# Node keys and edge counts of a graph kernel moved between SBUF and banks of PSUM

## The chip, the cores and the metric

The kernel runs on one core of a Trainium2 chip. The time is the device time in microseconds of one execution; smaller is better.

## What is computed

One graph layer (gated, with in- and out-neighbour means) and one mixture-of-experts layer, each added to its input.

```python
h = layernorm(x)                                  # x: 6250 nodes x 256
def conv(h, W, b, src, dst):                      # 100000 edges
    agg = segment_sum((h @ W.T + b)[src], dst)    # per receiving node
    cnt = segment_sum(ones, dst)
    return agg / max(cnt, 1)
inputs = concat(conv(h, W_in, b_in, src, dst), conv(h, W_out, b_out, dst, src))
gi, gh = inputs @ W_ih.T + b_ih, h @ W_hh.T + b_hh
r, z = sigmoid(gi_r + gh_r), sigmoid(gi_z + gh_z)
x = x + (1 - z) * h + z * tanh(gi_n + r * gh_n)
x = x + experts(layernorm(x))                     # router, best 2 of 6, three matmul layers each
```

## The kernel before

The nodes lie in 49 buckets of 128. Edges are sorted by receiving node, once for each direction, into tiles of 128 edges; four tiles are a batch (a *visit*), and a bucket needs five visits or so, the first and last of them often shared with its neighbours. The direction d = 0 (in) comes first, then d = 1 (out), then the experts.

**Gathering.** POOL issues, tile after tile, an indirect DMA that fetches 128 rows of the normalised nodes (fp16 high and low halves, 512 wide) from DRAM into a ring in SBUF (line 447). The ring has 16 tiles for the in-direction and 32 for the out-direction; POOL waits for slot_done before it takes a slot again. SyncE counts landed batches (line 535).

**Summing.** DVE makes, for each visit, four one-hot matrices: it compares the receivers of the edges (SBUF) with the node numbers of the bucket, `node_key` (SBUF, f32, two buckets' keys side by side), in one instruction of 128 x 512 elements (line 1121 for the in-direction, line 1440 for the out-direction). The key itself is a sum of a column count and the bucket's number (lines 1112 and 1428). PE (`bucket_sum`) clears the bucket's sum (line 1737) and count (line 1739), then multiplies each one-hot with the tile's rows (line 1754) and with a column of ones (line 1755), and ends the bucket with line 1767. Sums use banks 4 and 6 of PSUM, counts banks 5 and 7, by k: even and odd buckets in turn in the in-direction, always k = 0 in the out-direction.

```python
pe.wait_ge(S["evac_done"], j + (d * (BUCKETS + 1) + 1))
t.matmul(sums[k][:, :], zeros16[:, 0:P], zeros16[:], start=True, ...)
t.matmul(counts[k][:, 0:1], zeros16[:, 0:P], ones_col[:], start=True, ...)
```

**Reading the in-direction's means.** DVE waits for the bucket's end, reads the count (lines 1141 and 1142), takes the reciprocal (line 1145, `inv_ready`); ACT scales the high half (line 613), DVE adds the low half (line 1148), ACT stores the mean to DRAM. Beside this the second sort runs: in the first buckets rank products (lines 1659 and 1660) with copies on ACT and DVE, then in 41 buckets bursts of sort products (line 1678), each fed by DVE (lines 1022 and 1025) and ACT (line 621). A bucket's order on PE is: sort products, clearing, visits but the last, sort products, last visit.

**Out-direction.** The node tile's gates are computed in the same loop, two tiles a turn (`pair_body`, a *pair*). PE: bucket sum of tile 2q + 2, gate products (lines 1819 to 1821, with the transposes of line 1838 and 1840 between), transposes of the next tile, router, bucket sum of tile 2q + 3, gate products, list products, transposes. Banks 0 to 3 hold transposes, the reset and input gates, the new gate (`n_bank`, bank 2) and the router. DVE: count and reciprocal (lines 1242 to 1247), mean (line 1252), key of the next bucket (line 1428), low halves (lines 1261, 1264), layernorm, the next bucket's compares (line 1440), then the new gate's input from bank 2 (lines 1278 and 1280, which gives `pre_new_ready`), then line 1235 and the rest. The order on every engine is written out by hand; an engine runs its instructions in that order.

Of the kernel before, what the change touches and what calls it, by code (L numbers as in the profile page):

```python
# [13 lines left out]
F32 = mybir.dt.float32  # L14
# [9 lines left out]
P = 128  # L24
# [73 lines left out]
def gnn_moe_program(nc, x, edges, w, out, table, lists, means, routed):  # L98
    ctx = ExitStack()
    with ctx:  # L100
# [86 lines left out]
        first_row = carve("sort", [64], I32)  # L187
        ones16 = sb("ones16", [NB, P], F16)
        bucket_key = sb("bucket_key", [P, NB + 1], F32)
        node_key = sb("node_key", [P, 2, P], F32)  # L190

        decode_work = [carve("live", [NS], I32) for _ in range(3)]
        at["live"] = max(at["live"], LIVE + WIDE_RING * D)
# [139 lines left out]
        store_landed = [sem(f"store_landed{i}") for i in range(2)]  # L333
        rows_in = [[sem(f"rows_in{i}_{k}") for k in range(STREAMS)] for i in range(2)]
        N_CONSTS = 21
        sums, counts = (banks[4], banks[6]), (banks[5], banks[7])
        sort_hi, sort_lo = banks[0:2], banks[2:4]
        owners = (banks[4:6], banks[6:8])

# [542 lines left out]
        def _(v):  # L882
# [224 lines left out]
            def first_onehots(d, j, k):  # L1107

                v.sem_inc(S["turn"], 1)
                lo = v.value_load(first_batch[0:1, d, bass.ds(j, 1)], min_val=0, max_val=BATCHES - 1)  # L1110
                hi = v.value_load(first_batch[0:1, d, bass.ds(j + 1, 1)], min_val=0, max_val=BATCHES - 1)
                e.tensor_scalar(node_key[:, k, :], iota_cols[:, 0:P], bucket_key[:, bass.ds(j, 1)], None, ALU.add
                                ).then_inc(S["key_ready"], 1)
                v.wait_ge(S["key_ready"], j + (d * BUCKETS + 1))
                v.sem_inc(S["turn"], 1)

                def visit(b):
                    at_ = b + j
                    v.wait_ge(S["node_onehot_used"], at_ + (d * VISITS + 1))
                    v.sem_inc(S["turn"], 1)  # L1120
                    e.tensor_tensor(  # L1121
                        onehot_node[:, bass.ds((at_ + d * VISITS) % OH, 1), :, :].rearrange("p a s m -> p (a s) m"),
                        receiver[d][:, bass.ds(b * BATCH, BATCH)].rearrange("p (s o) -> p s o", o=1
                                                                            ).to_broadcast([P, BATCH, P]),
                        node_key[:, k:k + 1, :].to_broadcast([P, BATCH, P]),
                        ALU.is_equal).then_inc(S["node_onehot_ready"], 1)

                visit(lo)
                return lo, hi, visit
# [8 lines left out]
            def bucket_mean(d, j, k, dest):  # L1138

                v.wait_ge(S["bucket_done"], j + (d * BUCKETS + 1))  # L1140
                e.tensor_scalar(has_edge[:, bass.ds(j, 1)], counts[k][:, 0:1], 1.0, None, ALU.min)
                e.tensor_scalar(inv_count[:, 0:1], counts[k][:, 0:1], 1.0, LO_SCALE, ALU.max, ALU.mult
                                ).then_inc(S["inv_step"], 1)
                v.wait_ge(S["inv_step"], j + (d * BUCKETS + 1))
                e.reciprocal(inv_count[:, 1:2], inv_count[:, 0:1]).then_inc(S["inv_ready"], 1)
                v.wait_ge(S["inv_ready"], j + (d * BUCKETS + 1))
                v.wait_ge(S["hi_mean_ready"], j + (d * BUCKETS + 1))
                e.scalar_tensor_tensor(out=dest, in0=sums[k][:, D:2 * D], scalar=inv_count[:, 1:2],  # L1148
                                       in1=hi_mean[:], op0=ALU.mult, op1=ALU.add).then_inc(S["evac_done"], 1)
# [88 lines left out]
            def out_means(r, o):  # L1238

                j = r * 2 + o  # L1240
                v.wait_ge(S["bucket_done"], j + (BUCKETS + 1))
                e.tensor_scalar(inv_count[:, 0:1], counts[0][:, 0:1], 1.0, LO_SCALE, ALU.max, ALU.mult
                                ).then_inc(S["inv_step"], 1)
                e.tensor_scalar(flags[:, 0:2, 1:2], counts[0][:, 0:1].rearrange("p (a o) -> p a o", o=1).to_broadcast([P, 2, 1]),
                                1.0, None, ALU.min)
                v.wait_ge(S["inv_step"], j + (BUCKETS + 1))
                e.reciprocal(inv_count[:, 1:2], inv_count[:, 0:1]).then_inc(S["inv_ready"], 1)  # L1247
                e.tensor_copy(flags[:, 0:2, 0:1], has_edge[:, bass.ds(j, 1)].rearrange("p (a o) -> p a o", o=1
                                                                            ).to_broadcast([P, 2, 1])).then_inc(S["flags_ready"], 1)
                v.wait_ge(S["inv_ready"], j + (BUCKETS + 1))  # L1250
                v.wait_ge(S["hi_mean_ready"], j + (BUCKETS + 1))
                e.scalar_tensor_tensor(out=mean_b[:], in0=sums[0][:, D:2 * D], scalar=inv_count[:, 1:2],
                                       in1=hi_mean[:], op0=ALU.mult, op1=ALU.add).then_inc(S["evac_done"], 1)
# [171 lines left out]
                        for i in range(count)]  # L1425

            def next_key(j, k):
                e.tensor_scalar(node_key[:, k, :], iota_cols[:, 0:P], bucket_key[:, bass.ds(j, 1)], None, ALU.add
                                ).then_inc(S["key_ready"], 1)

            def node_onehots(j, k, lo, hi):
# [4 lines left out]
                def visit(b):  # L1436
                    at_ = b + j
                    v.wait_ge(S["node_onehot_used"], at_ + (VISITS + 1))
                    v.sem_inc(S["turn"], 1)
                    e.tensor_tensor(  # L1440
                        onehot_node[:, bass.ds((at_ + VISITS) % OH, 1), :, :].rearrange("p a s m -> p (a s) m"),
                        receiver[1][:, bass.ds(b * BATCH, BATCH)].rearrange("p (s o) -> p s o", o=1
                                                                            ).to_broadcast([P, BATCH, P]),
                        node_key[:, k:k + 1, :].to_broadcast([P, BATCH, P]),
                        ALU.is_equal).then_inc(S["node_onehot_ready"], 1)

                visit(lo)
# [152 lines left out]
        def _(pe):  # L1600
# [132 lines left out]
            def bucket_sum(d, j, k=0, ends=None, between=None):  # L1733
# [2 lines left out]
                pe.wait_ge(S["evac_done"], j + (d * (BUCKETS + 1) + 1))  # L1736
                t.matmul(sums[k][:, :], zeros16[:, 0:P], zeros16[:], start=True, stop=False,
                         skip_group_check=True)
                t.matmul(counts[k][:, 0:1], zeros16[:, 0:P], ones_col[:], start=True, stop=False,
                         skip_group_check=True)  # L1740

                def visit(b, frees):
# [8 lines left out]
                    for q in range(BATCH):  # L1751
                        oh = hots[:, bass.ds(buf, 1), q * P:q * P + P].rearrange("p a m -> p (a m)")
                        rows = batches[:, bass.ds(part, 1), q * 2 * D:(q + 1) * 2 * D].rearrange("p a m -> p (a m)")
                        summed = t.matmul(sums[k][:, :], oh, rows, start=False, stop=False, skip_group_check=True)  # L1754
                        ins = t.matmul(counts[k][:, 0:1], oh, ones_col[:], start=False, stop=False,  # L1755
                                       skip_group_check=True)
                        if q == BATCH - 1 and frees:
                            summed.then_inc(S["slot_done"], BATCH)
# [5 lines left out]
                if between is not None:  # L1764
                    between()
                visit(hi, False)
                t.matmul(counts[k][:, 0:1], zeros16[:, 0:P], ones_col[:], start=False, stop=True,
                         skip_group_check=True).then_inc(S["bucket_done"], 1)

            def rank_bucket(j, before, between):  # L1770
# [145 lines left out]
            def gate_products(r, o):  # L1916
# [3 lines left out]
                rz_products(r, o, 1)  # L1920
                n_products(r, o, 1)

            for o in range(2):
                turn_a(0, o)
                bucket_sum(1, o)
                if o == 0:
                    clear_list()
                gate_products(0, o)
# [152 lines left out]
```

## Time and profile before

| | us |
|---|---|
| median of 3 runs (lowest, highest) | 2994.25 (2994.16, 2998.76) |
| the profiled execution, its own time | 2996.77 |
| its span, first to last instruction | 2995.0 |
| PE busy | 2501.6 (84%) |
| POOL busy | 2125.4 (71%) |
| DVE busy | 1777.3 (59%) |
| ACT busy | 1259.9 (42%) |
| in-direction gathers on POOL | 477.0 to 1523.5 |
| out-direction gathers on POOL | 1523.5 to 2534.2 |
| mean granted clock of TensorE | 0.929 |

An engine's busy time does not include the time in which it waits, branches or issues. PE is TensorE, PEld its weight loads, DVE VectorE, ACT ScalarE, POOL GpSimd, SP SyncE (SPq its queue). Names of tiles stand as out<-in; `dense`, `live`, `over` and `sort` are regions of SBUF that several tiles share (the one-hots are `dense`, the in-direction's receivers `live`), `bank` is PSUM. A granted clock of 1.00 is 2.4 GHz, 0.50 is 1.2 GHz.

### The profile page before, as it was taken

To read this page: it belongs to the slowest core of one execution; us is meant where nothing else is said; L and a number is where in the kernel's file an instruction comes from. 1 tells how busy PE (TensorE), PEld (TensorE's weight loads), DVE (VectorE), ACT (ScalarE), POOL (GpSimd) and SP (SyncE) were. 2 spreads that over 40 slices of the span, in tenths; PEclk is the share of its full clock that TensorE was granted. 3 is DMA by queue.
4 is the path that set the end of the run, shared out by engine and by line. 5 is a ranking of instruction groups with operands and counts; after the bars stand their busy time and mean duration, and the time that the engine had idled before them with its cause. 6 is when DMAs were issued, how large, how long until landed. Compare 5 with 4: busy or idle time off the path is not lost. (4 is left out here: it accounts for less than half of the span.)

```text
span 2995.0 us, 61130 instructions
## 1 busy us (share of the span) xinstructions
PE 2501.6 (84%) x14573; PEld 1553.9 (52%) x14574; DVE 1777.3 (59%) x5446; ACT 1259.9 (42%) x1998; POOL 2125.4 (71%) x2083
## 2 busy tenths in 40 slices
PE   6899997669999998898858878888788888598995
PEld 2455553225545544454425555555555555377774
DVE  8877777775555555555446666666666766522221
ACT  7387771337667665666502112111112211144443
POOL 0377776776777777777777777777777776267775
PEclk9999999779999999999969999999999998699998
DMA  5011102344333333333344444444444443145543
GB/s 173 2 44 36 45 26 76 102 151 120 107 106 110 109 105 101 108 107 104 109 116 129 128 121 130 130 126 127 122 130 130 131 126 110 40 66 79 82 79 52
DMA packets 175616, 298.87 MB, mean 100 GB/s; under 512 B 49155, under 2 KB 120836, under 8 KB 175494
## 3 DMA queue, kind: packets, MB, share of 16 engines
q0 software_dynamic: 103936, 234.01, 30.1%
q10 hardware_dynamic: 49718, 41.41, 4.4%
q1 hardware_dynamic: 21840, 22.20, 2.3%
q14 instruction: 90, 0.74, 0.1%
q8 instruction: 32, 0.52, 0.1%
HBM read 255.56 MB, written 41.90 MB: 99 GB/s over the span
## 5 line engine op out<-in xcount | busy, mean ns | idle before, releaser
L447 POOL DMA_INDIRECT ring<-split_rows,live x782 | 793.9, 1015 | 265.3 <-issue 233.4
L447 POOL DMA_INDIRECT over<-split_rows,gather_row x782 | 771.3, 986 | 238.1 <-issue 231.4
L1678 PE MATMUL bank<-over,over 128*128 128x393 f16 x5248 | 905.7, 332 | 17.4 <-ACT over L621 13.7
L1678 PEld LDWEIGHTS bank<-over,over 128*128 128x128 f16 x5248 | 510.6, 98 | 389.3 <-ACT over L621 14.4
L621 ACT ACTIVATE over<-live,live 128x788 f16<-128x788 f16 x588 | 504.1, 938 | 252.2 <-PE bank L1678 182.0
L1754 PE MATMUL bank<-over,dense 128*128 x976 | 289.5, 399 | 150.3 <-SPq L535 75.2
L408 POOL DMA_INDIRECT list<-sort,sort x254 | 267.8, 1054 | 188.8 <-DVE sort L1006 106.3
L1754 PE MATMUL bank<-ring,dense 128*128 x976 | 290.2, 406 | 123.6 <-SPq L535 74.0
L1755 PE MATMUL bank<-ones_col,dense 128*128 128x1 f16 x1952 | 332.0, 170 | 0.0
L1022 DVE TENSOR_SCALAR over<-iota_cols,live,live 128x128 f32<-128x128 f16 x784 | 233.9, 351 | 140.1 <-PE bank L1678 140.1
L621 ACT ACTIVATE over<-live,sort 128x788 f16<-128x788 f16 x264 | 233.7, 942 | 79.9 <-PE bank L1678 73.6
L1754 PEld LDWEIGHTS bank<-over,dense 128*128 x976 | 98.3, 101 | 312.2 <-issue 230.3
L1754 PEld LDWEIGHTS bank<-ring,dense 128*128 x976 | 99.9, 102 | 275.2 <-issue 187.3
L2003 PE MATMUL bank<-over,over 128*128 128x256 f32 x864 | 207.3, 404 | 29.1 <-issue 27.4
L475 POOL DMA_INDIRECT out<-over,dense x108 | 174.7, 1618 | 77.3 <-issue 52.0
L613 ACT ACTIVATE hi_mean<-bank,inv_count 128x256 f32<-128x256 f32 x98 | 46.5, 474 | 432.4 <-DVE inv_count L1247 242.8
L1819 PE MATMUL bank<-dense,dense 128*128 128x256 f32 (+1 forms) x588 | 227.5, 387 | 0.0
L1121 DVE TENSOR_TENSOR dense<-live,node_key 128x512 f32 x244 | 169.3, 694 | 89.2 <-DVE dense L1148 40.5
L1022 DVE TENSOR_SCALAR over<-iota_cols,sort,sort 128x128 f32<-128x128 f16 x528 | 168.3, 343 | 86.8 <-PE bank L1678 86.0
L1820 PE MATMUL bank<-w_gate_low,dense 128*128 128x256 f32 (+1 forms) x588 | 212.0, 361 | 0.0
L1821 PE MATMUL bank<-dense,dense 128*128 128x256 f32 (+1 forms) x588 | 209.8, 357 | 0.0
L2003 PEld LDWEIGHTS bank<-over,over 128*128 128x128 f32 x864 | 175.2, 204 | 59.0 <-issue 32.3
(307 smaller groups left out, 3551.0 us busy)
## 6 DMA issues: line engine op xcount, KB each, us to landing
norm<-in_x SPq DMA_DIRECT2D x20, 640.0 KB
ring<-split_rows,live POOLq DMA_INDIRECT x782
over<-split_rows,gather_row POOLq DMA_INDIRECT x782, 2.7
split_rows<-over SPq DMA_DIRECT2D x10, 640.0 KB, 3.4
dense<-in_x ACTq DMA_DIRECT2D x50, 128.0 KB
dense<-in_edge_means ACTq DMA_DIRECT2D x50, 128.0 KB
out<-dense ACTq DMA_DIRECT2D x25, 256.0 KB, 2.5
routed_rows<-dense ACTq DMA_DIRECT2D x25, 256.0 KB
```

Of the source, the lines that this page charges most:

```text
L408: g.indirect_dma_start(out=lists[0][:], out_offset=bass.IndirectOffsetOnAxis(ap=list_at[:, t_:t_ + 1], axis=0), in_=payload[:, 0, t_:t_ + ...
L447: g.indirect_dma_start(out=rings[d][:, i % ring_slots[d], :], out_offset=None, in_=table[:], in_offset=bass.IndirectOffsetOnAxis(ap=gather ...
L475: g.indirect_dma_start(out=out[:], out_offset=bass.IndirectOffsetOnAxis(ap=token[:, 2 * i + h:2 * i + h + 1], axis=0), in_=result[:, i % S ...
L621: a.activation(out_, iota_half, ACT.Sign, scale=-1.0, bias=slot_of[d][:, bass.ds(t, 1)]).then_inc(S["column_ready"], 1)
L1022: ins = e.tensor_scalar(words, iota_cols[:, 0:P], row_of[d][:, bass.ds(t, 1)], pay_word[d][:, bass.ds(t, 1)], ALU.is_equal, ALU.mult)
L1678: ins = t.matmul(bank[h][:, 0:HS + 1], rows_(half), slots(h), start=False, stop=False, skip_group_check=True)
L1754: summed = t.matmul(sums[k][:, :], oh, rows, start=False, stop=False, skip_group_check=True)
L1755: ins = t.matmul(counts[k][:, 0:1], oh, ones_col[:], start=False, stop=False, skip_group_check=True)
L1819: t.matmul(o, a_hi, b_hi, start=first, stop=False, skip_group_check=True)
L1820: t.matmul(o, a_hi, b_lo, start=False, stop=False, skip_group_check=True)
L1821: return t.matmul(o, a_lo, b_hi, start=False, stop=last, skip_group_check=True)
L2003: ins = t.matmul(stream_bank[k][:, m * 2 * P:(m + 1) * 2 * P], w_stage[:, k, n_, c, m * P:m * P + P], right[:, k, c, :], start=(c == 0), s ...
```

## The change

- `node_key` leaves SBUF. The keys of the in-direction stand in bank 7 of PSUM, those of the out-direction in bank 5; lines 1112, 1121, 1428 and 1440 write and read them there.
- The in-direction's counts of even and odd buckets stand in columns 0 and 1 of bank 5 (before: banks 5 and 7). The out-direction's count stands in column 0 of bank 2, the new gate's bank.
- Between the clearing of the sum and that of the count, PE waits for the reader of the bank: for bucket j of the in-direction until the reciprocal of bucket j - 1 is done (`inv_ready`), for bucket j of the out-direction until line 1280 has run for tile j - 1 (`pre_new_ready`). Bucket 0 has no such wait.
- Before its first transposes of the out-direction PE waits for `decoded` 4, the end of the reading of banks 0 to 3 by the list's decoding.

No instruction changes its place; PE gets the waits.

```diff
-        node_key = sb("node_key", [P, 2, P], F32)
...
-        sums, counts = (banks[4], banks[6]), (banks[5], banks[7])
+        sums = (banks[4], banks[6])
+        counts = ((banks[5][:, 0:1], banks[5][:, 1:2]), (banks[2][:, 0:1],))
+        node_keys = [bank[:, 0:2 * P].rearrange("p (a m) -> p a m", a=2) for bank in (banks[7], banks[5])]
...
-                e.tensor_scalar(node_key[:, k, :], iota_cols[:, 0:P], bucket_key[:, bass.ds(j, 1)], None, ALU.add
+                e.tensor_scalar(node_keys[d][:, k, :], iota_cols[:, 0:P], bucket_key[:, bass.ds(j, 1)], None, ALU.add
...
-                        node_key[:, k:k + 1, :].to_broadcast([P, BATCH, P]),
+                        node_keys[d][:, k:k + 1, :].to_broadcast([P, BATCH, P]),
                         ALU.is_equal).then_inc(S["node_onehot_ready"], 1)
...
-                e.tensor_scalar(has_edge[:, bass.ds(j, 1)], counts[k][:, 0:1], 1.0, None, ALU.min)
+                e.tensor_scalar(has_edge[:, bass.ds(j, 1)], counts[0][k], 1.0, None, ALU.min)
...
-                e.tensor_scalar(inv_count[:, 0:1], counts[0][:, 0:1], 1.0, LO_SCALE, ALU.max, ALU.mult
+                e.tensor_scalar(inv_count[:, 0:1], counts[1][0], 1.0, LO_SCALE, ALU.max, ALU.mult
...
                 t.matmul(sums[k][:, :], zeros16[:, 0:P], zeros16[:], start=True, stop=False,
                          skip_group_check=True)
-                t.matmul(counts[k][:, 0:1], zeros16[:, 0:P], ones_col[:], start=True, stop=False,
+                if not (isinstance(j, int) and j == 0):
+                    pe.sem_inc(S["turn"], 1)
+                    pe.wait_ge(S["pre_new_ready" if d else "inv_ready"], j)
+                t.matmul(counts[d][k], zeros16[:, 0:P], ones_col[:], start=True, stop=False,
                          skip_group_check=True)
...
+            pe.wait_ge(S["decoded"], 4)
             for o in range(2):
                 turn_a(0, o)
                 bucket_sum(1, o)
```

## Rows read from the trace of the kernel before

**Rows 1.** Windows of line 447 (stretch, us in it, POOL busy (count), PEclk, DMA share, GB/s)
```profile
690.00:1523.50 833.50, 638.35 (x635) 0.97 0.37 107
1523.50:2534.20 1010.70, 771.32 (x782) 0.92 0.43 127
```

**Rows 2.** Line 447's instructions: duration ns min/median/max, first and last start us
```profile
L447 POOL DMA_INDIRECT ring<-split_rows,live x782: 940/946/5519, 477.0 to 1522.3; - x196
```

**Rows 3.** Waits over the span: engine, line, what for (us in total, times, longest)
```profile
PE bank L1754 <- SPq L535: 149.1, 83, 6.3
```

**Rows 4.** Windows of line 1767 alone, last product of a bucket (PE busy (count))
```profile
691.00:1514.90 823.90, 6.37 (x40) 3.80 (x39) 0.97 0.37 107
1555.00:2541.10 986.10, 7.88 (x48) 5.57 (x48) 0.93 0.43 126
```

**Rows 5.** Timeline about 2018 us, DVE and POOL (start, us, line, operation, names, count)
```profile
2017.20 0.69 DVE L1440 TENSOR_TENSOR dense<-receiver,node_key 128x512 f32 x1
...
2017.49 1.23 POOL L447 DMA_INDIRECT over<-split_rows,gather_row  x1 [0.30 <-issue]
...
2018.60 0.68 DVE L1235 TENSOR_TENSOR dense<-bank,dense 128x512 fp32r<-128x512 f32 x1
...
2019.02 0.95 POOL L447 DMA_INDIRECT over<-split_rows,gather_row  x1 [0.30 <-issue]
```

**Rows 6.** Timeline of an in-direction bucket, 1003 to 1011 us
```profile
1003.01 0.16 DVE L1145 RECIPROCAL inv_count<-inv_count 128x1 f32<-128x1 f32 x1
...
1005.23 3.08 DVE L1121 TENSOR_TENSOR dense<-live,node_key 128x512 f32 x4 [0.96 <-DVE dense L1148]
...
1007.04 1.30 POOL L447 DMA_INDIRECT ring<-split_rows,live  x1 [0.30 <-issue]
...
1010.71 0.17 PE L1739 MATMUL bank<-ones_col,zeros 128*128 128x1 f16 x1
```

**Rows 7.** Timeline of an early in-direction bucket, 576 to 577 us
```profile
576.56 0.17 DVE L1145 RECIPROCAL inv_count<-inv_count 128x1 f32<-128x1 f32 x1
...
577.04 0.60 PE L1754 MATMUL bank<-ring,dense 128*128 x1 [2.67 <-DVE dense L1121]
```

**Rows 8.** Timeline of PE and DVE in an out-direction pair, 1997 to 2046 us
```profile
1997.76 0.17 PE L1739 MATMUL bank<-ones_col,zeros 128*128 128x1 f16 x1
...
2005.88 0.16 PE L1767 MATMUL bank<-ones_col,zeros 128*128 128x1 f16 x1
...
2007.08 0.48 DVE L1252 SCALAR_TENSOR_TENSOR mean_b<-bank,inv_count,hi_mean 128x256 f32<-128x256 f32 x1 [0.49 <-ACT hi_mean L613]
...
2016.94 0.17 PE L1739 MATMUL bank<-ones_col,zeros 128*128 128x1 f16 x1
...
2018.26 0.42 DVE L1280 SCALAR_TENSOR_TENSOR dense<-dense,bank 128x256 f32<-128x256 f32 x1
...
2023.51 0.39 PE L1754 MATMUL bank<-over,dense 128*128 x1 [1.08 <-SPq L535]
...
2024.48 0.16 PE L1767 MATMUL bank<-ones_col,zeros 128*128 128x1 f16 x1
...
2035.21 0.17 PE L1739 MATMUL bank<-ones_col,zeros 128*128 128x1 f16 x1
...
2035.28 0.42 DVE L1280 SCALAR_TENSOR_TENSOR dense<-dense,bank 128x256 f32<-128x256 f32 x1
...
2044.22 0.39 PE L1754 MATMUL bank<-over,dense 128*128 x1 [2.19 <-SPq L535]
...
2045.72 0.17 PE L1767 MATMUL bank<-ones_col,zeros 128*128 128x1 f16 x1
```

**Rows 9.** Windows behind the wait at 2044.2 us: busy of each engine, PEclk
```profile
2044.60:2048.00 3.40, 3.40 (x14) 2.25 (x11) 1.57 (x8) 0.47 (x1) 2.60 (x3) 0.50 0.36 92
```

**Rows 10.** Timeline of PE, 2067 to 2081 us
```profile
2067.34 0.17 PE L1767 MATMUL bank<-ones_col,zeros 128*128 128x1 f16 x1
...
2080.19 0.17 PE L1739 MATMUL bank<-ones_col,zeros 128*128 128x1 f16 x1
```

More of the change, by code:

```diff
@@ L1140, in bucket_mean @@
                 v.wait_ge(S["bucket_done"], j + (d * BUCKETS + 1))
-                e.tensor_scalar(has_edge[:, bass.ds(j, 1)], counts[k][:, 0:1], 1.0, None, ALU.min)
-                e.tensor_scalar(inv_count[:, 0:1], counts[k][:, 0:1], 1.0, LO_SCALE, ALU.max, ALU.mult
+                e.tensor_scalar(has_edge[:, bass.ds(j, 1)], counts[0][k], 1.0, None, ALU.min)
+                e.tensor_scalar(inv_count[:, 0:1], counts[0][k], 1.0, LO_SCALE, ALU.max, ALU.mult
                                 ).then_inc(S["inv_step"], 1)
@@ L1241, in out_means @@
                 v.wait_ge(S["bucket_done"], j + (BUCKETS + 1))
-                e.tensor_scalar(inv_count[:, 0:1], counts[0][:, 0:1], 1.0, LO_SCALE, ALU.max, ALU.mult
+                e.tensor_scalar(inv_count[:, 0:1], counts[1][0], 1.0, LO_SCALE, ALU.max, ALU.mult
                                 ).then_inc(S["inv_step"], 1)
-                e.tensor_scalar(flags[:, 0:2, 1:2], counts[0][:, 0:1].rearrange("p (a o) -> p a o", o=1).to_broadcast([P, 2, 1]),
+                e.tensor_scalar(flags[:, 0:2, 1:2], counts[1][0].rearrange("p (a o) -> p a o", o=1).to_broadcast([P, 2, 1]),
                                 1.0, None, ALU.min)
@@ L1427, in next_key @@
             def next_key(j, k):
-                e.tensor_scalar(node_key[:, k, :], iota_cols[:, 0:P], bucket_key[:, bass.ds(j, 1)], None, ALU.add
+                e.tensor_scalar(node_keys[1][:, k, :], iota_cols[:, 0:P], bucket_key[:, bass.ds(j, 1)], None, ALU.add
                                 ).then_inc(S["key_ready"], 1)
@@ L1443, in visit @@
                                                                             ).to_broadcast([P, BATCH, P]),
-                        node_key[:, k:k + 1, :].to_broadcast([P, BATCH, P]),
+                        node_keys[1][:, k:k + 1, :].to_broadcast([P, BATCH, P]),
                         ALU.is_equal).then_inc(S["node_onehot_ready"], 1)
@@ L1754, in visit @@
                         summed = t.matmul(sums[k][:, :], oh, rows, start=False, stop=False, skip_group_check=True)
-                        ins = t.matmul(counts[k][:, 0:1], oh, ones_col[:], start=False, stop=False,
+                        ins = t.matmul(counts[d][k], oh, ones_col[:], start=False, stop=False,
                                        skip_group_check=True)
@@ L1766, in bucket_sum @@
                 visit(hi, False)
-                t.matmul(counts[k][:, 0:1], zeros16[:, 0:P], ones_col[:], start=False, stop=True,
+                t.matmul(counts[d][k], zeros16[:, 0:P], ones_col[:], start=False, stop=True,
                          skip_group_check=True).then_inc(S["bucket_done"], 1)
```

## The prediction

> **What bounds the kernel now.** I read the windows of the row gathers first, because two thirds of the span is one long series of them: line 447 issues 782 gathers for the in-direction and 782 for the out-direction, one after the other on POOL. In the out-direction the 782 fill 1010.7 us [rows 1], 1.29 us each, and the timeline shows every one starting 0.30 us after the last, with no wait for anything else [rows 5]. Next comes the wait view: PE, the consumer, waited 149.1 us in 83 waits for landed rows [rows 3]. About 0.5 us of each of these is the time that PE's loop needs anyway, so 149.1 - 83 x 0.5 = 108 us are real, 1.1 us for each of the 97 bucket steps. POOL is the bound, PE follows 5% behind. The bucket view gives the pace: 40 bucket ends in 823.9 us, so 21.1 us a bucket in the in-direction, and 48 in 986.1 us, so 20.5 us a bucket or 41.1 us a pair in the out-direction [rows 4].
>
> **What the key's place does to a gather.** A gather takes 946 ns in the median, 940 at least [rows 2]. The mean is higher: 638.35 us / 635 = 1005 ns and 771.32 / 782 = 986 ns [rows 1]. The timeline shows which are long. The gather of 2017.49 began while a compare of line 1440 was running, 2017.20 to 2017.89, and took 1.23 us: it lost 0.28 us. The next one, of 2019.02, began while line 1235's subtraction was running, an operation of the same 512 elements with one input in PSUM, and took 0.95 us [rows 5]. In the other direction the gather of 1007.04 took 1.30 us inside a series of four compares [rows 6]. The compares read both inputs from SBUF (the receivers and node_key); after the change one comes from PSUM, as in line 1235. I take it that no gather waits for a compare then.
>
> The price: in the out-direction all excess is 771.32 - 782 x 0.946 = 31.5 us. In the in-direction it is 638.35 - 635 x 0.946 = 37.6 us, of which one gather of 5519 ns [rows 2] has 4.6 us by itself, so 33 us. The compares are as many in both directions (244). I take 30 us of gather time for each direction; the bounds are 0 (the gathers are slow for another reason) and 33.
>
> **In-direction.** 30 us over 635 gathers are 0.047 us each; a gather then takes 833.5 / 635 - 0.047 = 1.265 us and a bucket (782 / 49 = 16.0 gathers) 20.2 us instead of 21.1. PE's own pace is 21.1 - 1.1 = 20.0 us, so POOL stays the bound, but only just: in the buckets where PE is the slower one, the ring of 16 rows (one bucket) makes POOL wait. I count 80% of 30: **24 us gained**, with bounds 0 and 30. The new wait before the first count (inv_ready) costs nothing here: the reciprocal that it waits for ended at 1003.17 and PE came to the count's clearing at 1010.71, with line 1678's sort products between [rows 6]. If these did not stand between, it would cost the 0.8 us from the bucket's end to the reciprocal's. In the early buckets the reciprocal is late, 576.73, but PE's first row product waited until 577.04 for its one-hot anyway [rows 7], and the later ones wait for compares that DVE makes after the reciprocal. Zero; below 1 us each for seven buckets if that cover were gone. What queues behind this wait on PE are the bucket's row products, and for those, POOL's slots.
>
> **Out-direction.** Here the new wait bites. A bucket's count may be cleared only after the pre-activation of the tile before it (line 1280) has been read from the same bank. DVE does that behind the five compares of the very bucket that PE wants to start. First bucket of the pair: PE cleared at 2016.94, line 1280 ended at 2018.68; with 0.1 us for the signal PE stands 1.84 us. Second: 2035.21 against 2035.70, so 0.59 us [rows 8]. Behind the wait are the row products of that bucket, then its gates; DVE waits for the bucket's end. So the loop is closed: bucket end, gates, DVE's chain, line 1280, next bucket.
>
> A second cost is less plain. In the first bucket PE's sequencer had run ahead while the engine was busy: from clearing to end took 2024.48 - 2016.94 = 7.54 us, less 0.58 us of waiting for rows (1.08 - 0.5), so 6.96. Where the sequencer comes late, the same five visits take 2005.88 - 1997.76 = 8.12 us [rows 8]. A stalled sequencer cannot run ahead, so the first bucket pays 8.12 - 6.96 = 1.16 us more.
>
> The pair's sum, from bucket end 2005.88 to bucket end 2045.72: 39.84 us; less real row waits 0.58 and 2.19 - 0.5 = 1.69; less 0.37 us because its last visit ran slowly (four products in 1.50 us instead of 1.13, 2023.51 to 2024.48 with the end): 37.2 us is the loop's own time [rows 8]. Plus 1.84 + 0.59 + 1.16 = 3.6: 40.8 us. Then the clock: behind the 2.19 us idle of 2044.2 the granted clock was 0.50, 1.2 GHz, in the next 3.4 us, while PE had work all the time [rows 9]. The new stall makes an idle of about the same length before every first bucket, so I count one slow stretch a pair; in it two visits take 1.8 us instead of 1.6, 0.4 us. **41.2 us a pair**, against POOL's 2 x 15.96 x 1.25 = 39.9 and 41.1 now. PE and DVE's loop becomes the bound, and the 30 us that POOL wins are not seen: 24 pairs x 0.1 = **3 us lost**. Bounds: POOL's pace (24 x 1.2 = 29 us gained) and, for a worse clock, the third rival.
>
> **DVE.** The compare itself: line 1440 takes 0.69 us, and line 1235, with an input in PSUM, 0.68 [rows 5]. I take no change. Readers of PSUM of 256 elements take 0.42 and 0.48 us (lines 1280 and 1252) [rows 8]; that spread of 0.06 us is my upper bound for one compare. The Trainium skill ("VectorE: DVE Perf Modes", the section on the TRN2 errata) speaks against this change: it gives 62 cycles more for a source in PSUM than for one in SBUF, an estimate of 65 ns a compare. By it the sum would be about that of the fourth rival below, and line 1235's row does not bear it out. Writing the key (98 times) to PSUM is short and off the path. The one added wait for the decoded list stands before PE's first transposes of the out-direction, whose tile comes later from the same list's users on ACT and DVE: nothing.
>
> **Sum.** -24 + 3 = -21 us. The profiled execution took 2996.8 us (span 2995.0), the median of the runs is 2994.25, 2.5 us below it; I carry the difference to the median: **2973 us**. What a measurement of this kernel can tell from no change is 0.2%, 6 us.
>
> **Rivals.**
> 1. POOL stays the bound in both directions, because the loop has more slack than this pair shows (the stall lies beside waits that shrink with it). For: the two row waits of this pair add to 2.3 us. Against: 3.6 us is more than that. Time: 2994 - 24 - 29 = 2941 us. Chance 0.15.
> 2. Slower: the slow clock does not end within the visits but reaches the gate products. PE's work from a bucket's end to the next clearing took 2035.21 - 2024.48 = 10.73 us at full clock [rows 8] and 2080.19 - 2067.34 = 12.85 us after a slow stretch that reached into it [rows 10]. 2.1 us a pair, 24 times, is 51 us: 2973 + 51 = 3024 us. It decides once the pair costs over 0.9 us more than I count (21 / 24). For: such stretches stand in the trace now; against: the new idle lies ahead of seven microseconds of row products, in which the clock can return. Chance 0.20.
> 3. The change does not do what it says for POOL: gathers beside compares stay long. In-direction 0, out-direction 3 us, and the row waits then come on top of a part of the stalls, some 10 us: about 3007 us. Against it is line 1235's gather [rows 5]. Chance 0.10.
> 4. The compare gets slower by 0.06 us: ten a pair lie ahead of line 1280, 0.6 us, 24 times is 15 us: 2988 us. Chance 0.10.
>
> **How the numbers follow.** The forecast has 0.45, its own range 2955 to 2992. Of it 0.36 is faster, 0.06 the same, 0.03 slower; rival 1 is faster (0.15); rival 2 slower (0.20); rival 3 splits 0.04 the same and 0.06 slower; rival 4 is 0.07 faster, 0.03 the same. Faster 0.58, same 0.13, slower 0.29. The range reaches to rivals 1 and 2: 2941 to 3024, leaving out half of each of their own spreads.
>
> **What would show it.** Right: gathers' mean near 950 ns in both directions, a bucket in 20.2 to 20.6 us in the in-direction, about 41.2 us for a pair, PE's waits for rows nearly gone in the out-direction and replaced by a wait for line 1280, POOL now waiting for slots there, one slow-clock stretch a pair. Wrong, if gathers beside compares still take 1.2 us; if the pair takes under 40.2 us, or over 42 with the slow clock in the gate products; or if the compares take over 0.72 us.

## The result

The change takes 2946.89 us (median; 2946.27 to 2950.89) against 2994.2 us of the kernel before: ratio 0.9844, 95% interval 0.9832 to 0.9857. That is 47 us faster, where 21 us had been forecast; the range (2941 to 3024 us) holds it. A second series of the same kernel, beside other runs, gave 2947.98 us, ratio 0.9847 (0.9833 to 0.9860). The profiled execution took 2950.89 us, its span is 2949.2 us. The lines have numbers one to four higher: 447 is now 448, 1280 is 1281, 1739 is 1743, 1754 is 1758, 1767 is 1771.

The windows of the gathers and of the buckets' last products, as in [rows 1, 4] (stretch, us in it, busy time of the line and its count, granted clock, DMA share, GB/s), then the gathers by direction (duration ns min/median/max, first and last start):

```profile
690.00:1501.56 811.56, 612.19 (x636) 0.98 0.38 110
1501.71:2486.14 984.43, 745.13 (x782) 0.92 0.45 130
691.88:1493.25 801.37, 6.38 (x39) 0.99 0.38 110
1532.89:2497.52 964.63, 7.86 (x48) 0.93 0.45 129
L448 POOL DMA_INDIRECT over<-split_rows,gather_row x782: 942/946/1348, 1501.7 to 2485.2; - x196
```

The mean gather fell from 1005 to 963 ns in the in-direction (612.19 / 636) and from 986 to 953 ns in the out-direction; the median did not move. The 39 intervals from bucket end 8 to 47 (one of the 40 records is missing here) took 801.4 us instead of 823.9: 22.5 us less, where I had counted 24. The 48 out-direction intervals took 964.6 us instead of 986.1: **21.5 us less, where I had counted 3 more**. A pair takes 40.2 us, not 41.2. By the two profiled spans (2995.0 and 2949.2 us) the rest of the program differs by 2 us.

The timeline shows what became of the gathers beside compares, against [rows 5]:

```profile
2024.27 3.81 DVE L1441 TENSOR_TENSOR dense<-receiver,bank 128x512 f32 x5
...
2025.22 0.95 POOL L448 DMA_INDIRECT over<-split_rows,gather_row  x1 [0.30 <-issue]
2026.47 0.94 POOL L448 DMA_INDIRECT over<-split_rows,gather_row  x1 [0.30 <-issue]
2027.72 0.94 POOL L448 DMA_INDIRECT over<-split_rows,gather_row  x1 [0.30 <-issue]
```

Three gathers in a row began while the five compares ran, and none lost anything. Over the whole out-direction of this trace 140 gathers began during a compare, and not one of them was long. The compares themselves, by the page's groups of before and of after (count, busy us, mean ns, idle time before):

```profile
L1121 DVE TENSOR_TENSOR dense<-live,node_key 128x512 f32 x244 | 169.3, 694 | 89.2 <-DVE dense L1148 40.5
```
```profile
L1122 DVE TENSOR_TENSOR dense<-live,bank 128x512 f32 x244 | 167.8, 688 | 90.0 <-DVE dense L1149 41.4
```

The wait view of PE over the whole span, against [rows 3] (us in total, times, longest):

```profile
PE bank L1758 <- SPq L536: 69.8, 61, 5.1
PE bank L1743 <- DVE dense L1281: 47.6, 46, 2.6
PE bank L1743 <- DVE inv_count L1146: 18.6, 6, 7.6
```

The stall that I had forecast is there: 46 waits of 1.04 us in the mean for the pre-activation of line 1281, and the waits for rows fell from 149.1 to 69.8 us. The in-direction's new wait shows in six early buckets (18.6 us), where PE's first row product had waited for its one-hot before [rows 7]; such waits for a one-hot of the in-direction fell from 33.1 to 3.7 us.

One pair on PE (bucket end, clearing, first products of visits, bucket end, clearing, bucket end), against [rows 8]:

```profile
2016.15 0.16 PE L1771 MATMUL bank<-ones_col,zeros 128*128 128x1 f16 x1
...
2028.93 0.18 PE L1743 MATMUL bank<-ones_col,zeros 128*128 128x1 f16 x1 [1.57 <-DVE dense L1281]
2029.82 0.60 PE L1758 MATMUL bank<-over,dense 128*128 x1 [0.71 <-issue]
...
2031.64 0.59 PE L1758 MATMUL bank<-over,dense 128*128 x1
...
2033.05 0.38 PE L1758 MATMUL bank<-over,dense 128*128 x1
...
2034.48 0.39 PE L1758 MATMUL bank<-over,dense 128*128 x1 [0.33 <-issue]
...
2036.87 0.16 PE L1771 MATMUL bank<-ones_col,zeros 128*128 128x1 f16 x1
...
2048.08 0.18 PE L1743 MATMUL bank<-ones_col,zeros 128*128 128x1 f16 x1 [0.35 <-DVE dense L1281]
...
2056.01 0.16 PE L1771 MATMUL bank<-ones_col,zeros 128*128 128x1 f16 x1
```

| stretch of the pair | counted, us | measured, us |
|---|---|---|
| bucket end to first clearing | 11.06 + 1.84 = 12.90 | 2016.15 to 2028.93: 12.78 |
| its five visits | 6.96 + 1.16 = 8.12 | to 2036.87: 7.94 |
| bucket end to second clearing | 10.73 + 0.59 = 11.32 | to 2048.08: 11.21 |
| its five visits | 10.51 - 1.69 - 0.37 = 8.45 | to 2056.01: 7.93 |
| slow clock, extra | 0.4 | none beyond the 7.94 |
| sum | 41.2 | 39.86 |

Both stalls are as forecast, within 0.12 us. What is wrong stands in the visits of the second bucket and in the clock. (The prediction's 0.37 us for the slow last visit of the second bucket is read unevenly: its 1.50 us run from the first product to the start of line 1767, 2044.22 to 2045.72, and its 1.13 us from 2023.51 to the end of line 1767, 2024.64. Measured between the same marks it is 1.50 against 0.97, so 0.53 us [rows 8].) The mean pair, with its occasional sixth visit and row wait, is 0.3 us above this one, 40.2 us.

### The profile page after: what moved, and what is told of

Same layout as the page of the kernel before. It is cut to its first block and busy times, and to the rows that moved or that the text cites. A ratio compares the mean times of both kernels' runs of the same rounds, so it can differ in the third digit from the quotient of the medians.

```text
span 2949.2 us, 61250 instructions
## 1 busy us (share of the span) xinstructions
PE 2497.6 (85%) x14573; PEld 1533.5 (52%) x14574; DVE 1776.3 (60%) x5446; ACT 1260.0 (43%) x1998; POOL 2065.5 (70%) x2083
## 5 line engine op out<-in xcount | busy, mean ns | idle before, releaser
L448 POOL DMA_INDIRECT ring<-split_rows,live x782 | 762.2, 975 | 276.5 <-issue 228.5
L448 POOL DMA_INDIRECT over<-split_rows,gather_row x782 | 745.1, 953 | 238.1 <-issue 232.3
L1758 PE MATMUL bank<-over,dense 128*128 x976 | 313.1, 433 | 83.2 <-issue 65.1
L1759 PE MATMUL bank<-ones_col,dense 128*128 128x1 f16 x1952 | 338.5, 173 | 0.0
L1758 PEld LDWEIGHTS bank<-over,dense 128*128 x976 | 107.0, 110 | 256.5 <-issue 190.9
L1122 DVE TENSOR_TENSOR dense<-live,bank 128x512 f32 x244 | 167.8, 688 | 90.0 <-DVE dense L1149 41.4
L1823 PE MATMUL bank<-dense,dense 128*128 128x256 f32 (+1 forms) x588 | 213.2, 363 | 0.0
L1824 PE MATMUL bank<-w_gate_low,dense 128*128 128x256 f32 (+1 forms) x588 | 199.6, 339 | 0.0
L1825 PE MATMUL bank<-dense,dense 128*128 128x256 f32 (+1 forms) x588 | 198.8, 338 | 0.0
```

The costliest lines, as they stand in the source:

```text
L448: g.indirect_dma_start(out=rings[d][:, i % ring_slots[d], :], out_offset=None, in_=table[:], in_offset=bass.IndirectOffsetOnAxis(ap=gather ...
L1759: ins = t.matmul(counts[d][k], oh, ones_col[:], start=False, stop=False, skip_group_check=True)
L1823: t.matmul(o, a_hi, b_hi, start=first, stop=False, skip_group_check=True)
L1824: t.matmul(o, a_hi, b_lo, start=False, stop=False, skip_group_check=True)
L1825: return t.matmul(o, a_lo, b_hi, start=False, stop=last, skip_group_check=True)
```

## The experiments

Each was timed beside the kernel before on the same chip; ratios are against it. In the versions with added lines the line numbers shift by a few. The diffs are shortened at "..."; they leave out declarations, such as that of `node_key` where it is in SBUF again.

**One direction at a time.** `in_only` leaves the out-direction as it was (the wait for `decoded` 4 goes too):

```diff
-        counts = ((banks[5][:, 0:1], banks[5][:, 1:2]), (banks[2][:, 0:1],))
-        node_keys = [bank[:, 0:2 * P].rearrange(...) for bank in (banks[7], banks[5])]
+        counts = ((banks[5][:, 0:1], banks[5][:, 1:2]), (banks[5][:, 0:1],))
+        node_keys = [banks[7][:, 0:2 * P].rearrange(...), node_key]
...
-                if not (isinstance(j, int) and j == 0):
+                if d == 0 and not (isinstance(j, int) and j == 0):
```

> The in-direction's part alone: keys in bank 7, both counts in bank 5 with the wait for inv_ready; the out-direction has its key in SBUF and its count in bank 5 with no new wait, as before. Theory (gathers wait for compares that read both inputs from SBUF): gathers' mean in the in-direction near 975 ns and 22 to 24 us less between bucket ends 8 and 47, the out-direction at 41.1 us a pair and gathers at 986 ns, so about 2971 us. Rival 1 (the out-direction's key bank also relieves something in the in-direction, or the start of the out-direction matters): under 15 us gained here. Rival 2 (the whole 47 us comes from the in-direction, the out-direction gains only by starting early): 2950 us or less.

Measured: 2969.99 us, ratio 0.9914 (0.9901 to 0.9928). `out_only` is the mirror image (in-direction's counts in banks 5 and 7 and key in SBUF, wait only for d == 1).

> The out-direction's part alone: key in bank 5, count in bank 2 behind the wait for line 1281's read; the in-direction as before. Theory: pair at 40.2 us instead of 41.1, 24 pairs x 0.95 = 23 us less, gathers' mean in the out-direction 953 ns, in the in-direction 1015 ns as before; about 2971 us, and with the other part alone the two gains add to the 47 us of the change within 5 us. Rival: the pair was short in the change only because the in-direction left PE less behind; then the pair stays over 40.7 us here and the time over 2983 us.

Measured: 2974.35 us, ratio 0.9921 (0.9908 to 0.9935). The windows of the buckets' last products, in_only, then out_only:

```profile
691.53:1489.96 798.43, 6.37 (x40) 0.98 0.38 110
1530.23:2515.14 984.91, 7.87 (x48) 0.94 0.43 127
```
```profile
693.70:1519.19 825.49, 6.36 (x40) 0.97 0.37 107
1558.76:2523.27 964.51, 7.83 (x48) 0.93 0.44 129
```

Each direction gains by its own part and only there: 798.4 us beside 984.9, and 825.5 beside 964.5. The two ratios give 26 and 24 us, together 49 us, against the change's 47: they add within their intervals. The part that I forecast at +3 us is worth -24 alone.

**The waits without the keys.** `waits_only` has the change's counts and both waits, and the key in SBUF:

```diff
-        node_keys = [bank[:, 0:2 * P].rearrange(...) for bank in (banks[7], banks[5])]
+        node_keys = [node_key, node_key]
```

> Counts and both new waits as in the change, the keys in SBUF as before. Theory A (the gain is the key's place; the loop of PE and DVE with its stall takes 40.2 us a pair by itself, POOL with blocked gathers 41.1): no time is gained in the in-direction, the out-direction is set by POOL, stalls and row waits overlap for the most part, pair 41.1 to 41.5 us, time 2994 to 3004 us, gathers' means 1015 and 986 ns. Theory B (my forecast's loop of 41.2 us and 1.16 us for a sequencer that can't run ahead are right and something else in the change gave 1 us a pair back): pair 41.5 us or more, over 3004 us. Rival (the gain comes from where the counts are, not from the keys): gathers short here too, time under 2985 us.

Measured: 2995.03 us, ratio 0.9995 (0.9986 to 1.0004): nothing, theory A. Its windows (buckets' last products, then the out-direction's gathers) and PE's wait for line 1282 over the span:

```profile
692.54:1514.80 822.26, 6.37 (x39) 0.97 0.37 107
1554.89:2542.49 987.60, 7.88 (x48) 0.93 0.43 126
1523.47:2538.13 1014.66, 775.35 (x782) 0.92 0.43 126
PE bank L1744 <- DVE dense L1282: 45.7, 46, 2.3
```

The gathers are long again (775.35 us), and 45.7 us of stalls cost 1.5 us in the out-direction, because POOL sets its pace at 41.1 us a pair. So the whole gain is the key's place, and the waits cost nothing as long as POOL is the slower one. In the in-direction (822.3 us beside 823.9) the wait for inv_ready costs nothing, as forecast.

**Taking the stall away.** `swap_after` lets DVE compute a tile's pre-activation ahead of the next bucket's compares:

```diff
-                node_onehots(q * 2 + 3, 1, lo, mid)
-                new_rows(q, 2, 3)
+                new_rows(q, 2, 3, (q * 2 + 3, 1, lo, mid))
...
                 e.scalar_tensor_tensor(out=gate_tmp, ...).then_inc(S["pre_new_ready"], 1)
+                if hots is not None:
+                    node_onehots(*hots)
```

> The change, and VectorE computes the pre-activation (lines 1279 and 1281) of a tile before the five compares of the next bucket instead of behind them. Theory (the stall before the clearing of the count is on the path, POOL is 0.3 us a pair behind the loop): the waits for line 1281 vanish, POOL becomes the bound at 39.9 us a pair, 6 to 7 us less than the change, about 2940 us. Rival 1 (the stall only changes its name: PE's first row product now waits for the bucket's first compare, 0.69 us and the key behind line 1281): the same time as the change within 3 us. Rival 2: the compares come so late that PE waits for several of them and ACT's part of the chain starts late, over 1 us a pair more, 2970 us or more.

Measured: 2952.4 us, ratio 0.9850 (0.9837 to 0.9864), not to be told from the change. Windows (last products, gathers, both out-direction) and PE's waits over the span:

```profile
1531.70:2493.29 961.59, 7.87 (x48) 0.95 0.44 130
1500.53:2486.17 985.64, 746.23 (x782) 0.94 0.44 130
PE bank L1758 <- SPq L536: 109.5, 79, 5.2
PE bank L1758 <- DVE dense L1443: 19.4, 23, 3.2
```

The waits for line 1281 are gone, and in their place stand 40 us more of waits for rows and 19.4 us for a one-hot. The loop's stall was worth 3 us: 964.6 to 961.6 us. PE won them by catching up with POOL: in both versions its first bucket ended 31.2 us after the first gather's start, but the last one 7.1 us behind the end of the gathers here and 11.4 us in the change. POOL's own pace is 985.64 / 782 = 1.26 us a gather, 40.2 us a pair, level with the pair of the change. My 39.9 us for it was 0.3 us too low, so the 6 to 7 us that I expected were not to be had.

**How much slack each version has.** One more instruction of line 1279's kind stands ahead of it, with an unused result:

```diff
+                if between is not None:
+                    e.scalar_tensor_tensor(out=spare[:], in0=gates[:, 0:D], scalar=1.0,
+                                           in1=n_bank[:, D:2 * D], op0=ALU.add, op1=ALU.mult)
                 next_(e.scalar_tensor_tensor(out=gate_tmp, in0=gates[:, 0:D], scalar=1.0,
```

In the change (`delay_after`), with all waits and SBUF keys (`delay_waits`), and in the swapped order (`delay_swap`):

> The change, and in the pairs' loop one more VectorE instruction of line 1279's kind (256 elements, one input in PSUM, 0.41 us and some 0.06 us to the next) ahead of line 1279 of each tile, whose result nobody uses: 0.95 us a pair more in the loop from a bucket's end over line 1281 to the next clearing, nothing on POOL. Theory (in the change this loop sets the out-direction, 40.15 us a pair, POOL's own pace is 40.06): the pair grows to 41.1 us, the wait for line 1281 by 0.45 us each, time 20 to 23 us more than the change, about 2968 us. Rival (POOL sets the out-direction in the change too and the stall has slack): 0 to 6 us more.

> The same extra instruction in the version with the keys in SBUF and the new waits. Theory (POOL sets the out-direction there with 41.1 us a pair, and the loop takes 40.15 + 0.95 = 41.1 us): the slack is just used up, pair 41.2 to 41.5 us, 0 to 8 us more than without the instruction, 2995 to 3003 us. Rival (no slack, every stall is paid): 20 us or more, 3015 us.

> The same extra instruction in the version that computes the pre-activation ahead of the compares. There the stall was gone and the pair took 40.07 us, which I take for POOL's own pace. Theory: the loop without the stall has some slack, so that less than half of 0.95 us a pair is seen: 0 to 11 us more than without the instruction, pair 40.1 to 40.5 us. Rival (the swap left the loop as long as it was, only under another name): 20 us more, pair 41.0 us.

Measured: 2963.77 us (ratio 0.9886, 0.9869 to 0.9902), 3007.88 us (1.0033, 1.0020 to 1.0046), 2947.26 us (0.9833, 0.9818 to 0.9847). The instruction's real price, in delay_after's timeline:

```profile
2032.42 0.41 DVE L1281 SCALAR_TENSOR_TENSOR spare<-dense,bank 128x256 f32<-128x256 f32 x1
2032.75 0.41 DVE L1283 SCALAR_TENSOR_TENSOR dense<-dense,bank 128x256 f32<-128x256 f32 x1
```

It is 0.33 us to the next start, not the 0.47 that I had taken: independent instructions overlap at their ends. So 0.66 us a pair. The windows of the last products, out-direction, of the three; then of delay_waits' gathers:

```profile
1530.77:2509.40 978.63, 7.83 (x48) 0.91 0.43 128
```
```profile
1556.48:2555.38 998.90, 7.84 (x48) 0.91 0.42 125
1524.93:2548.18 1023.25, 783.85 (x782) 0.90 0.42 125
```
```profile
1531.46:2493.69 962.23, 7.85 (x48) 0.96 0.43 130
```

In the change it costs 978.6 - 964.6 = 14.0 us, 0.61 us in each of the loop's 23 turns: nearly all of the 0.66. So in the change POOL has no slack to give, and the loop of PE and DVE sets the pace, though POOL's own is level with it. In the swapped version it costs 0.6 us in all: POOL sets the pace there. With the keys in SBUF it costs 11.3 us, where POOL should have covered it, a miss of my theory. The last row shows why: the gathers themselves grew by 783.85 - 775.35 = 8.5 us, since the shifted compares met more of them (187 of the 782 took over 0.97 us, against 137 in `waits_only`). With blocked gathers POOL's pace is no constant; it hangs on when DVE does what.

**What blocks a gather.** Five extra compares a pair with unused results, in DVE's idle time ahead of bucket ends, once with both inputs in SBUF (`extra_sbuf`), once with the key from PSUM (`extra_psum`):

```diff
+            def idle_compares(count, k):
+                for i in range(count):
+                    e.tensor_tensor(spare[:, i, :, :],
+                                    receiver[1][:, 0:BATCH].rearrange(...).to_broadcast([P, BATCH, P]),
+                                    receiver[1][:, 0:P].rearrange(...).to_broadcast([P, BATCH, P]), ALU.is_equal)
```
```diff
-                                    receiver[1][:, 0:P].rearrange(...).to_broadcast([P, BATCH, P]), ALU.is_equal)
+                                    node_keys[1][:, k:k + 1, :].to_broadcast([P, BATCH, P]), ALU.is_equal)
```

> The change, and five more compares a pair on VectorE (two and three of them, put where it idles 2.3 and 3.5 us before a bucket's end; same shape as the real ones, 128x512, about 0.6 us each to the next, result unused), with both inputs in SBUF. Theory (a gather that begins during an operation that reads two inputs from SBUF stands until that operation ends): 115 more such compares; the real ones cost 25 to 30 us of gather time for some 240, so 12 to 14 us more gather time in the out-direction, gathers' mean there 968 to 971 ns, and since POOL and the loop are level, 10 to 14 us more than the change, 2957 to 2961 us. Rival (what blocked was the reading of the key's one column block as a shared operand, or the write of the one-hots that PE reads): no longer gathers, time as the change within 3 us.

> The same five extra compares a pair, but with the key from PSUM as second input. Theory: no gather is longer, mean 953 ns in the out-direction, the idle time of VectorE covers them, time as the change within 3 us. Rival (it is VectorE's occupation with 512-element compares in itself that slows gathers): as long as with the inputs in SBUF.

> The change itself, as the measure for the two runs beside it and for the three versions with other orders: 2947 to 2951 us, pair 40.2 us.

Measured: 2982.32 us (0.9962, 0.9949 to 0.9976), 2945.03 us (0.9834, 0.9820 to 0.9847), and 2947.98 us for the change beside them. Gathers of the out-direction in windows, first extra_sbuf, with the timeline of one place, then extra_psum:

```profile
1500.20:2523.64 1023.44, 783.97 (x782) 0.91 0.42 125
2044.94 2.82 POOL L449 DMA_INDIRECT over<-split_rows,gather_row  x1 [0.30 <-issue]
2045.06 1.88 DVE L1471 TENSOR_TENSOR spare<-receiver 128x512 f16<-128x512 f32 x3
```
```profile
1500.16:2484.25 984.09, 744.78 (x782) 0.92 0.44 130
```

The same instruction costs 34 us with its key in SBUF and nothing with its key in PSUM; there DVE's idle time covers the 115 extra compares (2945.03 us beside 2947.98). The size was underestimated (12 to 14 us): 38.9 us of gather time over 115 compares is 0.34 us each. The timeline shows why: three compares back to back ran from 2045.06 to 2046.94, and the gather that had begun at 2044.94 ended at 2047.76, 1.87 us late. It was held through all three.

The trace of the kernel before gives the rule for the real compares. In the out-direction 125 gathers began while a compare was running. 114 of them were long, each by the time that the compare still had to run less 0.12 us, to within 0.013 us, and together by 29.9 us, which is nearly all of the excess. ([rows 5]: the compare had 0.40 us to go, the gather lost 0.28.) The other 11 lost nothing; their compare had begun less than 0.03 us before them or had less than 0.06 us to go. None of the 23 gathers that began up to 0.4 us ahead of a compare lost anything. So a gather is held where the compare was there first, and a real compare holds it only to its own end, while the extra ones hold it to the end of the row. The difference that the timelines show is that the extra ones overlap at their ends (three of 0.68 us in 1.88) and the real ones have about 0.09 us between them (five of 0.69 us in 3.81); that these gaps let the gather in was not tested by itself.

**Where the visits' time went.** PE's idle time between two visits of the out-direction was mostly 0.51 us before and 0.42 to 0.44 us in the change and in `waits_only`. Two more kernels are the kernel before with only this in front of the clearing of the count; in `wait_met` the wait is for a value that inv_ready passed long ago:

```diff
+                if d == 1 and not (isinstance(j, int) and j == 0):
+                    pe.sem_inc(S["turn"], 1)
+                    pe.wait_ge(S["pre_new_ready"], j)
```
```diff
-                    pe.wait_ge(S["pre_new_ready"], j)
+                    pe.wait_ge(S["inv_ready"], j)
```

> The kernel before, with the out-direction's wait for line 1280 ahead of the count's clearing, but count in bank 5 and keys in SBUF as before. It asks for the cause of the shorter visits: in every version with the count in bank 2 and the wait, PE's idle between two visits of an out-direction bucket is about 0.44 us, in the kernel before about 0.51. Theory A (the wait or its two added instructions in PE's stream make the visits' gaps shorter): 0.44 us here. Theory B (the count's bank does): 0.51 us here. The stalls stand as in the version with all waits, POOL sets the pace: 2994 to 3000 us by A, up to 5 us more by B.

> The kernel before, with the same two instructions ahead of the out-direction's clearing of the count, but the wait is for a value that inv_ready passed in the in-direction, so it never holds PE. If the two added instructions by themselves shorten the gaps (how the instructions lie in the stream): 0.44 us between visits. If it takes a real stall of the sequencer, or bank 2: 0.51 us as before. No change of time in either case, since POOL sets the pace: 2994 to 2998 us.

Measured: 2994.2 us (0.9993, 0.9984 to 1.0003) and 2995.3 us (0.9994, 0.9984 to 1.0003). First products of three visits of one bucket, of the kernel before, then of wait_met, then of two visits of wait_bank5:

```profile
2036.05 0.39 PE L1754 MATMUL bank<-over,dense 128*128 x1 [0.68 <-issue]
...
2037.68 0.39 PE L1754 MATMUL bank<-over,dense 128*128 x1 [0.52 <-issue]
...
2039.30 0.39 PE L1754 MATMUL bank<-over,dense 128*128 x1 [0.51 <-SPq L535]
```
```profile
2031.88 0.39 PE L1757 MATMUL bank<-over,dense 128*128 x1 [0.74 <-issue]
...
2033.41 0.39 PE L1757 MATMUL bank<-over,dense 128*128 x1 [0.42 <-issue]
...
2034.96 0.39 PE L1757 MATMUL bank<-over,dense 128*128 x1 [0.44 <-SPq L535]
```
```profile
2040.89 0.39 PE L1757 MATMUL bank<-over,dense 128*128 x1 [0.44 <-issue]
...
2042.44 0.39 PE L1757 MATMUL bank<-over,dense 128*128 x1 [0.44 <-issue]
```

Two instructions that never hold PE, outside the visits, make a visit's pitch 1.55 us instead of 1.62. The bank has no part in it, nor has the stall. Against this the first product comes later: 0.92 us after the clearing (2030.96 to 2031.88) instead of 0.84 (2035.21 to 2036.05). In all, a second bucket of five visits without a row wait or slow clock takes 7.95 to 7.97 us in `wait_met` and 8.08 to 8.12 before, 0.15 us less. It gains nothing in `wait_met`, since POOL sets the pace; in the change, where the loop does, it should be worth about as much a bucket, which was not measured by itself. What in the program's layout does it was not tried.

## Why the prediction missed

- **Gathers and the key's place: right.** Gathers beside compares take 0.95 us; the means are 963 and 953 ns. The Trainium skill ("SBUF — State Buffer", "Who interferes with whom") has a rule of this form, that a VectorE instruction with two SBUF inputs and a GpSimd instruction that reads SBUF contend for one pair of ports. It adds that the order of issue decides which of them stands. The pair extra_sbuf and extra_psum agrees for indirect gathers, 783.97 us against 744.78, and so do the 114 held gathers of the kernel before, whose compares had all begun at least 0.1 us before them; in extra_sbuf a gather that began just ahead of a row of compares (2044.94 against 2045.06) was held too. About 40 gathers of the change's out-direction are still long, 5.6 us in all, half of them beside lines 1286 and 1287, whose inputs are both in SBUF.
- **In-direction: right.** 22.5 us between bucket ends 8 and 47 against 24 forecast, and a ratio that is worth 26 us for this part alone. The wait for inv_ready cost nothing (822.3 us beside 823.9 in `waits_only`).
- **The stalls: right in place and size**, 12.78 us for 12.90 and 11.21 for 11.32 from bucket end to clearing.
- **The pair's sum, "41.2 us a pair": this step failed.** It should have been 40.2. Over 24 pairs the 1.0 us is the 24 us by which the forecast missed: -21.5 in place of +3. In the pair shown, 0.52 us is the visits of the second bucket, counted as 8.45 us and measured as 7.93. Of this, 0.34 us was misread in the rows of the kernel before. The slow last visit costs 0.53 us there and not 0.37 (above), and the gap that its row wait hides is 0.32 us and not 0.5, as the bucket at 1997.76 has it (first row; the second is the same gap in the change):

```profile
2004.90 0.39 PE L1754 MATMUL bank<-over,dense 128*128 x1 [0.32 <-issue]
```
```profile
2055.04 0.39 PE L1758 MATMUL bank<-over,dense 128*128 x1 [0.30 <-issue]
```

  With both, the second bucket's own time is 10.51 - 1.87 - 0.53 = 8.11 us, that of the other bucket (8.12). The remaining 0.18 us comes with the change's own instructions: three gaps of 0.51 us become 0.41 to 0.44, and the first product comes 0.09 us later (as in wait_met). Another 0.4 us is the slow clock: it does come, 0.59 granted in the mean of the 3.4 us after the clearing, mostly at 1.2 GHz,

```profile
2029.80:2033.20 3.40, 3.38 (x17) 0.59 0.40 115
```

  but it costs nothing more. Row products at the slow clock come 0.45 us apart instead of 0.24, and visits two and three follow without a gap. The fourth visit starts 5.55 us after the clearing (2034.48), and 5.54 us after it in the second bucket, at full clock (2053.62 and 2048.08). The bucket took 7.94 us, the one without slow clock 7.93. What the slow clock takes, the gaps give back, as long as it is short. Of the 21 first buckets with five visits 14 had 3.4 us at 1.2 GHz and took 7.91 to 7.96 us, as those at full clock did; 7 had 6.2 to 6.8 us of it and took 8.19 to 8.57. The remaining 0.4 us is 0.12 and 0.11 on the stalls' stretches and 0.18 on the first visits; the mean pair takes 0.3 of it back, part of it by those longer slow stretches.
- **The sequencer that cannot run ahead: right in size, the cause argued.** The five visits took 6.96 us with run-ahead and take 7.94 in the change, 1.0 us more where I had counted 1.16. In swap_after, where nothing holds PE at the clearing, a first bucket took 6.95 us again:

```profile
2022.63 0.17 PE L1743 MATMUL bank<-ones_col,zeros 128*128 128x1 f16 x1
...
2029.58 0.16 PE L1771 MATMUL bank<-ones_col,zeros 128*128 128x1 f16 x1
```

- **"The 30 us that POOL wins are not seen": wrong by the same sum.** The loop takes over as the bound, as said, but at 40.2 us a pair, 0.9 us below POOL's old pace and level with its new one, so nearly all of POOL's gain is seen. The first rival (2941 us, POOL stays the bound in both directions) came nearest in time. Its mechanism does not hold, since one more instruction in the loop costs nearly its full length (delay_after), but its reason, more slack than the pair showed, does.
- **POOL waiting for slots in the out-direction: not seen.** No wait there is longer than 0.3 us. The ring of 32 holds two buckets, and POOL, which ended 11 us ahead of PE instead of 7, was not held by it.
- **Second rival (slow clock in the gate products): the opposite came.** Both stretches with gate products, in the pair shown, have their full-speed length, and the mean gate product got faster. The groups of one of the three gate lines, before and after:

```profile
L1819 PE MATMUL bank<-dense,dense 128*128 128x256 f32 (+1 forms) x588 | 227.5, 387 | 0.0
```
```profile
L1823 PE MATMUL bank<-dense,dense 128*128 128x256 f32 (+1 forms) x588 | 213.2, 363 | 0.0
```

  The other two lines went from 361 to 339 and from 357 to 338 ns. The idle time now lies ahead of a bucket's row products, and no longer before its last visit, close to the gates. The one pair that the prediction was read from had its gates at full clock and does not show this.
- **Third rival:** refuted by the timeline.
- **Fourth rival:** a compare takes 688 ns where it took 694. The 65 ns more for a PSUM source that I had worked out as an estimate from the Trainium skill ("VectorE: DVE Perf Modes", TRN2 errata) are not there for a compare with one input in PSUM and one in SBUF; here the measurement decides.

The swapped order does not beat the change by what can be measured: 2952.4 and, with a useless instruction more, 2947.3 us, against 2946.9 and 2948.0. POOL's 1.26 us for each of 1564 gathers stand behind all of them.

## What to carry to other kernels

Where GpSimd's gathers are the bound, look at what VectorE reads while they run: moving one input of its long elementwise instructions to PSUM frees the gathers at no cost in the instruction. When a forecast hangs on which of two engines is slower by 1 us in 41, work out both paces as means over the whole loop, stage by stage, and give the tie its chance: a sum made from one pair, with one deduction taken between unlike marks, had an error as large as the margin. A slowdown within a stretch that has issue gaps is absorbed by those gaps as far as they reach, so it is not simply to be added on top.

## What the runs showed of the hardware

- A compare with both inputs in SBUF that is running when an indirect gather begins makes it late by the compare's remaining time less 0.12 us (114 gathers, to within 0.013 us). With one input in PSUM it holds none (140 gathers).
- Compares back to back hold one gather through all of them: a gather of 2.82 us beside three compares, 0.34 us lost for each extra compare, against 26.2 / 244 = 0.11 us for the real ones, which have short gaps between them.
- Two instructions in PE's stream outside the visits change the idle time between visits from 0.51 to 0.44 us, without any effect on what PE waits for. Cause open.
- At half clock PE's row products filled the gaps between visits: with 3.4 us of it a bucket's five visits took 7.91 to 7.96 us, as at full clock, and with 6.2 to 6.8 us of it 8.19 to 8.57.
- POOL's pace with blocked gathers moved by 8.5 us when VectorE's instructions shifted by 0.33 us a tile, with the number of compares unchanged.
